# One shared key copy per head pair in a cross attention, and the routing of a mixture of experts in two groups of batches

## What was changed

In the cross attention the key buffer gets 32 more columns, with room for context keys on both sides, so that one copy of 128 partitions serves both heads; each head's scores read a stretch that starts at another column. The key buffer and the context keys change places in SBUF. In the last mixture the routing of batches 0, 1 and 2 is done in one pass at the end of the self attention (12 small matmuls for the logits instead of 4, the same chain of operations on rows three times as wide), and that of batch 3 in pieces between the products of batch 1. The logits, the exponential and the top two of batches 1 and 2 are gone from the mixture; a load of ScalarE's table with both functions is asked for ahead of the border's logarithm. In both gated parts one residual is added in the middle of a batch, and one addition is left at its end. The old body of `top2_b` is left out of the diff.

```diff
@@ -452,10 +452,10 @@
             x_prob = c(6 * KEYS).rearrange("p (s k) -> p s k", s=3)
             MAIN = (0, S)
             x_qq = c(2 * T).rearrange("p (a t) -> p a t", a=2)
-            x_kt = c(2 * KEYS).rearrange("p (a t) -> p a t", a=2)
+            x_kc = c(2 * KEYS)[:, 0:8 * B * S].rearrange("p (h n) -> p h n", h=8)
             x_vv = c(2 * 4 * XH * XD).rearrange("p (a k n) -> p a k n", a=2, k=4)
             x_vc = c(B * XH * XD).rearrange("p (b n) -> p b n", b=B)
-            x_kc = c(8 * B * S).rearrange("p (h n) -> p h n", h=8)
+            x_kt = c(2 * (T + 2 * S)).rearrange("p (a t) -> p a t", a=2)
             x_neg, x_sums, x_inv = stat[:, 0:4], stat[:, 4:8], stat[:, 8:12]
             ot_lo, ot_hi = cent, dev
 
@@ -637,7 +637,7 @@
                     for a in range(2):
                         for r in range(2):
                             i = e.matmul(ps[:, 2 * r + a, 0:XHALF], x_qq[64 * r:64 * r + 64, n % 2, q * 128:q * 128 + 128],
-                                         x_kt[64 * r:64 * r + 64, n % 2, a * XHALF:(a + 1) * XHALF], start=True, stop=True)
+                                         x_kt[64 * r:64 * r + 64, n % 2, S * (1 - r) + a * XHALF:S * (1 - r) + (a + 1) * XHALF], start=True, stop=True)
                             if a == 1:
                                 i.then_inc(sem("scored"), 1)
 
@@ -842,9 +842,7 @@
 
                 def k_read(n):
                     e.wait_ge(sem("bank7_written"), qk_before["k", n] + 1)
-                    for r in range(2):
-                        i = e.tensor_copy(x_kt[64 * r:64 * r + 64, n % 2, MAIN[r]:MAIN[r] + T], ps[64 * r:64 * r + 64, 7, :])
-                    i.then_inc(sem("bank7_read"), 1)
+                    e.tensor_copy(x_kt[:, n % 2, S:S + T], ps[:, 7, :]).then_inc(sem("bank7_read"), 1)
 
                 def pv_read(g):
                     e.wait_ge(sem("pv_done"), g + 1)
@@ -956,7 +954,7 @@
                     if n >= 2:
                         e.wait_ge(sem("scored"), (n - 1) * 8)
                     for r in range(2):
-                        at_ = T * (1 - r)
+                        at_ = (S + T) * (1 - r)
                         i = e.tensor_copy(x_kt[64 * r:64 * r + 64, n % 2, at_:at_ + S],
                                           x_kc[64 * r:64 * r + 64, hp, b * S:b * S + S])
                     i.then_inc(sem("ctx_keys"), 1)
@@ -2208,6 +2206,8 @@
                     i.then_inc(sem("b5_proj"), 1)
 
             def b5_context_dve(e, b, i):
+                if i == 1:
+                    link(e, e.tensor_tensor(x_aux[:, b, :], x_aux[:, b, :], x_cur[:, b, :], ALU.add))
                 if (b, i) == (1, 0):
                     e.wait_ge(sem("b5_proj"), 1)
                     link(e, e.tensor_scalar(kc, ps[:, 6, 0:B * S].rearrange("p (b s) -> p b s", b=B), v("c_bk"),
@@ -2285,8 +2285,7 @@
             a_ln = sem("b5_inv")
 
             def b4_total(e, b):
-                link(e, e.tensor_tensor(x_aux[:, b, :], ps[:, 4 + b % 2, :], x_aux[:, b, :], ALU.add))
-                return e.tensor_tensor(x_aux[:, b, :], x_aux[:, b, :], x_cur[:, b, :], ALU.add)
+                return e.tensor_tensor(x_aux[:, b, :], ps[:, 4 + b % 2, :], x_aux[:, b, :], ALU.add)
             gated("b4f", FC, FW, hn, [n.done(b) for b in range(B)],
                   lambda i: wt["wg"][:, i * FW:(i + 1) * FW], lambda i: wt["wu"][:, i * FW:(i + 1) * FW],
                   lambda i: wt["wd"][0:FW, i * 128:(i + 1) * 128], act4,
@@ -2547,7 +2546,11 @@
                     e.memset(w_pad, 0.0)
                     e.tensor_copy(sel_bf, wt["sel"])
                 if step == 262:
-                    top2_b(e, 0)
+                    top2_first(e, 0)
+                    top2_second(e, 0)
+                    top2_weights(e, 0)
+                    top2_split(e, 0)
+                    r_weights(e, 0)
                 if step == 280:
                     r_turned(e, 0)
             hn6 = dev
@@ -2563,25 +2566,30 @@
             w_pad = c(QB * 128).rearrange("p (q n) -> p q n", q=QB)
             w_T = c(T // 2).bitcast(BF16)
             sel_bf = c(E1 * 64).bitcast(BF16)
-            w_mid, w_rest = (c(QB * E1).rearrange("p (q e) -> p q e", q=QB) for _ in range(2))
-            w_part = c(3 * QB * E1 // 2).bitcast(BF16).rearrange("p (i q e) -> p i q e", i=3, q=QB)
-            r8 = [c(QB * E1).rearrange("p (q e) -> p q e", q=QB) for _ in range(6)]
-            r1 = [c(QB) for _ in range(8)]
+            ROUTED = ((0, 1, 2), (3,))
+            group_of = lambda b: b // 3
+            w_part = [c(3 * len(g) * QB * E1 // 2).bitcast(BF16).rearrange("p (i b q e) -> p i b q e", i=3, b=len(g), q=QB)
+                      for g in ROUTED]
+            assert c.at <= 20992
+            c.at = 25088
+            r8 = [c(3 * QB * E1) for _ in range(8)]
+            r1 = [c(3 * QB) for _ in range(8)]
+            assert c.at <= 26624
             sel = sel_bf.rearrange("p (e n) -> p e n", e=E1)
-            rank = v("tie_rank", 0, QB * E1).rearrange("p (q e) -> p q e", q=QB)
-
-            assert c.at <= 20992
 
             def spread_bank(b, ex):
                 return 6 if b == 0 and ex >= 2 else 6 + ex % 2
 
-            def r_logit(e, b):
-                e.wait_ge(f_normed, 5 * B + b + 1)
-                if b:
-                    e.wait_ge(sem("r_wide"), 8 * b)
-                for q in range(QB):
-                    i = e.matmul(ps[:, 6, q * E1:q * E1 + E1], hn6[:, b, q * 128:q * 128 + 128], wt["m_gate"],
-                                 start=True, stop=True)
+            def r_logit(e, g):
+                for b in ROUTED[g]:
+                    e.wait_ge(f_normed, 5 * B + b + 1)
+                if g:
+                    e.wait_ge(sem("r_wide"), 2 * E1)
+                for n_, b in enumerate(ROUTED[g]):
+                    for q in range(QB):
+                        at_ = (n_ * QB + q) * E1
+                        i = e.matmul(ps[:, 6, at_:at_ + E1], hn6[:, b, q * 128:q * 128 + 128], wt["m_gate"],
+                                     start=True, stop=True)
                 i.then_inc(sem("r_logit"), 1)
 
             def r_turn(e, b):
@@ -2594,13 +2602,16 @@
             def r_spread(e, b, ex):
                 n_ = b * E1 + ex
                 e.wait_ge(sem("r_turned"), b + 1)
+                if (b, ex) == (2, 0):
+                    e.wait_ge(sem("r_shift"), 2)
                 if ex >= 2:
                     e.wait_ge(sem("r_wide"), n_ - 1 if b else n_)
                 e.matmul(ps[:, spread_bank(b, ex), :], sel[:, ex, :], w_T, start=True, stop=True).then_inc(sem("r_spread"), 1)
 
-            def r_exp(e, b):
-                e.wait_ge(sem("r_shift"), b + 1)
-                e.activation(r8[0], r8[0], ACT.Exp).then_inc(sem("r_exp"), 1)
+            def r_exp(e, g):
+                w = len(ROUTED[g]) * QB * E1
+                e.wait_ge(sem("r_shift"), g + 1)
+                e.activation(r8[0][:, 0:w], r8[0][:, 0:w], ACT.Exp).then_inc(sem("r_exp"), 1)
 
             def r_wide(e, b, ex):
                 n_ = b * E1 + ex
@@ -2609,48 +2620,67 @@
                     e.wait_ge(sem("b6f_gated"), (b - 1) * E1 * C1)
                 e.copy(wide_w[b % 2][:, ex, :], ps[:, spread_bank(b, ex), :]).then_inc(sem("r_wide"), 1)
 
...
+            def r_views(g):
+                nq = len(ROUTED[g]) * QB
+                return ([x[:, 0:nq * E1].rearrange("p (q e) -> p q e", q=nq) for x in r8], [x[:, 0:nq] for x in r1],
+                        lambda x: x.unsqueeze(2).to_broadcast([128, nq, E1]))
+
+            def ranked(e, g, eq):
+                n_ = len(ROUTED[g])
+                link(e, e.tensor_tensor(eq.rearrange("p (b q) e -> p b (q e)", b=n_), eq.rearrange("p (b q) e -> p b (q e)", b=n_),
+                                        v("tie_rank", 0, QB * E1).unsqueeze(1).to_broadcast([128, n_, QB * E1]), ALU.mult))
+
+            def top2_a(e, g):
+                (pr, *_), one, bc = r_views(g)
+                lg = ps[:, 6, 0:len(ROUTED[g]) * QB * E1].rearrange("p (q e) -> p q e", e=E1)
+                e.wait_ge(sem("r_logit"), g + 1)
+                link(e, e.tensor_reduce(one[0], lg, AX.X, ALU.max))
+                e.tensor_tensor(pr, lg, bc(one[0]), ALU.subtract).then_inc(sem("r_shift"), 1)
+
+            def top2_first(e, g):
+                (pr, eq, sel1, *_), one, bc = r_views(g)
+                e.wait_ge(sem("r_exp"), g + 1)
+                link(e, e.tensor_reduce(one[1], pr, AX.X, ALU.add))
+                link(e, e.reciprocal(one[2], one[1]))
+                link(e, e.tensor_tensor(pr, pr, bc(one[2]), ALU.mult))
+
+                link(e, e.tensor_reduce(one[3], pr, AX.X, ALU.max))
+                link(e, e.tensor_tensor(eq, pr, bc(one[3]), ALU.is_equal))
+                ranked(e, g, eq)
+
+            def top2_second(e, g):
+                (pr, eq, sel1, p2, *_), one, bc = r_views(g)
+                link(e, e.tensor_reduce(one[4], eq, AX.X, ALU.max))
```

(60 more changed lines are left out.)

## What the kernel has to compute

```python
B, T, D = 4, 512, 128            # batches, tokens, width; the context has 32 tokens

def _L0_xattn_ref(image_embeds, latents, ln1_g, ln1_b, ln2_g, ln2_b, Wq, Wkv, Wo):
    x = layer_norm(image_embeds, ln1_g, ln1_b)
    l = layer_norm(latents, ln2_g, ln2_b)
    q = l @ Wq
    kv = jnp.concatenate([x, l], axis=1) @ Wkv
    k, v = jnp.split(kv, 2, axis=-1)
    ...
    w = jax.nn.softmax(jnp.einsum('bhqd,bhkd->bhqk', q * scale, k * scale), axis=-1)
    out = jnp.einsum('bhqk,bhkd->bhqd', w, v)
    ...

def _L1_attn_ref(...):
    ...
    ffn = jax.nn.silu(hn @ wg) * (hn @ wu) @ wd
    return h + ffn

def _L1_ffn_ref(...):
    ...
    logits = jnp.einsum('th,eh->te', h, gate_w)
    rprobs = jax.nn.softmax(logits.astype(jnp.float32), axis=-1)
    topw, topi = jax.lax.top_k(rprobs, TOPK)
    topw = topw / jnp.sum(topw, axis=-1, keepdims=True)
    wfull = jnp.zeros((T, E), jnp.float32).at[jnp.arange(T)[:, None], topi].set(topw)
    for e in range(E):
        g = jax.nn.silu(h @ w1.T) * (h @ w3.T)
        out = out + jnp.einsum('tf,hf->th', g, w2[e]) * wfull[:, e:e + 1]
    return x + out

    # outside, after every part:
    x = _layernorm(x + part(x), axis=-1)
```

## Where the time went without the edit

| what | before |
|---|---|
| time, median of 3 runs | 1871.17 us (1862.91 to 1871.95) |
| the profiled execution, its own time | 1868.16 us |
| its span | 1866.3 us |
| busy: PE, DVE, ACT, POOL | 89%, 70%, 51%, 16% |
| chain that ended last: PE, DVE, ACT | 70%, 19%, 5% |
| key copies of the cross attention (L846, DVE) | 64, of 689 ns |
| second residual addition of the mixture (L2710, DVE) | 4, of 692 ns |
| mean granted TensorE clock | 0.955 of full speed |

### Profiler output for the unedited kernel

How to read it: one execution, slowest core, us unless ns; L and a number is a source line. 1 busy time by engine, 2 the same in 40 slices (tenths; PEclk the granted TensorE clock), 3 DMA queues, 4 the chain that set the end, 5 groups by cost and what they waited for, 6 DMA issues and landing times.

```text
span 1866.3 us, 24996 instructions
## 1 busy us (share of the span) xinstructions
PE 1661.8 (89%) x8069; PEld 738.9 (40%) x8074; DVE 1301.3 (70%) x3076; ACT 955.6 (51%) x2060; POOL 303.2 (16%) x465
## 2 busy tenths in 40 slices
PE   7899999999999989999899988444897899999998
PEld 3345444444445432222244331222443455444443
DVE  7676776767667768888575578999666677744333
ACT  3565556646555526666633566333235355664323
POOL 1000000000000121121177200000000222124443
PEclk9999999999999989999999999777799799999999
DMA  4000000000000211230000000000100423000000
GB/s 190 1 1 1 1 1 1 1 1 1 1 1 4 71 40 40 72 115 2 2 0 1 1 0 1 1 1 1 68 0 16 135 67 83 4 2 1 1 0 22
DMA packets 19807, 44.37 MB, mean 24 GB/s; under 512 B 3872, under 2 KB 13024, under 8 KB 18912
## 3 DMA queue, kind: packets, MB, share of 16 engines
q1 hardware_dynamic: 19200, 42.39, 7.4%
q10 hardware_dynamic: 480, 0.39, 0.1%
HBM read 32.74 MB, written 9.44 MB: 23 GB/s over the span
## 4 chain that ended last, share of the span: by engine, by line
PE 70%; DVE 19%; ACT 5%; issue 4%; POOL 0%; DMA 0%; ACTq 0%; POOLq 0%; SPq 0%; DVEq 0%
PE ps L675 8%; PE ps L639 6%; PE ps L653 6%; PE ps L1228 5%; PE ps L1266 5%; PE ps L1114 5%; PE ps L1701 3%; PE ps L1702 3%; PE ps L1598 3%; PE ps L1614 3%; PE ps L596 3%; PE ps L1709 3%; DVE arena L2065 2%; PE ps L628 2%; DVE arena L2046 2%
## 5 line engine op out<-in xcount | busy, mean ns | idle before, releaser
L1392 DVE TENSOR_REDUCE stat<-ps 128x1 f32<-128x512 f32 (+3 forms) x512 | 279.2, 582 | 84.9 <-PE ps L1118 41.1
L1323 ACT ACTIVATE arena<-ps 128x512 f32<-128x512 f32 (+3 forms) x512 | 246.8, 515 | 152.3 <-PE ps L1266 83.1
L777 ACT ACTIVATE arena<-ps,stat 128x544 f32<-128x544 f32 x256 | 180.4, 710 | 211.0 <-DVE stat L826 211.0
L826 DVE TENSOR_REDUCE stat<-ps 128x1 f32<-128x544 f32 x256 | 173.6, 720 | 153.5 <-PE ps L639 152.7
L1266 PE MATMUL ps<-arena 75*128 75x512 bf16 (+1 forms) x480 | 163.3, 344 | 11.7 <-ACT arena L1323 9.5
L1114 PE MATMUL ps<-arena 72*128 72x128 bf16 (+1 forms) x480 | 163.1, 349 | 8.0 <-DVE stat L1392 7.7
L675 PE MATMUL ps<-arena 128*64 128x512 f32 (+1 forms) x640 | 159.9, 611 | 6.7 <-DVE arena L846 5.9
L639 PE MATMUL ps<-arena 64*128 64x272 f32 x1024 | 152.0, 416 | 5.9 <-ACT arena L777 5.2
L785 ACT COPY arena<-ps 128x512 f32<-128x512 f32 x256 | 137.2, 593 | 16.5 <-PE ps L653 16.4
L653 PEld LDWEIGHTS ps<-wA_sb,arena 128*128 128x128 f32 x1024 | 115.9, 142 | 70.1 <-issue 68.9
L653 PE MATMUL ps<-wA_sb,arena 128*128 128x128 f32 x1024 | 139.2, 280 | 0.0
(11 more groups left out here) (393 smaller groups left out, 2816.0 us busy)
## 6 DMA issues: line engine op xcount, KB each, us to landing
arena<-b_parts SPq DMA_DIRECT2D x180, 96.0 KB
b_parts<-arena SPq DMA_DIRECT2D x64, 128.0 KB, 1.8
reg<-wM_dram SPq DMA_DIRECT2D x1, 3072.0 KB, 10.3
reg<-wB_dram SPq DMA_DIRECT2D x1, 2048.0 KB, 11.5
reg<-wM_dram SPq DMA_DIRECT2D x1, 2048.0 KB, 16.1
reg<-wD_dram SPq DMA_DIRECT2D x1, 1817.0 KB, 9.2
wF_sb<-wF_dram SPq DMA_DIRECT2D x1, 1476.0 KB, 19.3
reg<-b_parts SPq DMA_DIRECT2D x12, 96.0 KB
```

The source lines that it names most:

```text
L777: e.activation(prob_of(P, r).rearrange("p (a k) -> p a k", a=2), score_banks(r), ACT.Exp, bias=x_neg[:, at_:at_ + 1], accum_out=x_sums[:, ...
L826: e.tensor_reduce(x_neg[:, n % 4:n % 4 + 1], score_banks(r), AX.XY, ALU.max, negate=True).then_inc(sem("max_done"), 1)
L1323: e.activation(p_t[:, m % 8, q0:T], ps[:, S1 + m % S2, q0:T], ACT.Exp).then_inc(exp_done, 1)
L1392: e.tensor_reduce(nm[:, G % 2, u // 4, u % 4:u % 4 + 1], ps[:, step % S1, 0:keys(u)], AX.X, ALU.max, negate=True).then_inc(max_done, 1)
```

## Measured

New time over old: 0.9881, so faster.

The changed kernel takes 1844.93 us (median of 6 runs, 1843.81 to 1850.93) against 1868.91 us before (6 runs): a ratio of 0.9881, with a 95% interval of 0.9861 to 0.99. It is faster by 24 us, inside the range of 1844 to 1862 us and at its fast end.

The account below looks back on a forecast made before the run. Both places were taken as bound by chains across engines with little TensorE idle time. Gains of 10.5 + 9.5 - 2 + 1.4, about 19 us, gave 1852 us, range 1844 to 1862 us.

Parts of the forecast that it names:

- the key copy in the cross attention: Cross attention, fourth steps: one 128-partition copy replaces two, taking 0.31 to 0.36 us off each of 32 head pairs, 10 to 11 us.
- TensorE's wait for the copy: Cross attention, fourth step: the value projection waits behind the key copies; 0.31 to 0.36 us comes off each head pair.
- the 0.31 us of the maximum: Cross attention, fourth step: key copies make the maximum start 1.53 us after the scores, not 1.22 us, so 0.31 us late.
- the waits for the top two: Mixture: the turning of the weights waits 4.5 us for the top two, three times in all; that should go.
- two of three groups of logits: Mixture: two of three logit groups leave, each of about 1 us.
- the table loads: Mixture, batch 0: two of ScalarE's 1.28 us loads go with the exponential, one more with the early load; part of 3 to 4 us.
- the slow matmuls of batch 0: Mixture, batch 0: after idling 1.73 us TensorE takes 1.92 us for a matmul pair, mostly 1.02 us; part of 3 to 4 us.
- The border's cost: Border before the mixture: pays about 2 us for eight more small matmuls and some mostly idle VectorE time.
- The early residuals: End of each gated part: residuals added early give 0.7 us each, 1.4 us in all.
- The two large terms: Cross attention's key copy, 10.5 us in the sum, and the mixture's routing, 9.5 us in the sum.

## Afterwards

### Why the prediction was right

**The main cause: the key copy in the cross attention.** The forecast was that one copy of 128 partitions takes as long as one of 64, and that 0.31 to 0.36 us of each head pair's fourth step go, 10 to 11 us. The copies measure 691 ns (128 x 512) and 689 ns (64 x 512, two of them before). That a copy goes by elements per partition agrees with the Trainium skill, VectorE: DVE Perf Modes, "Why `tensor_reduce` can't reduce along partition axis", which has each of the 128 lanes as a pipeline of its own. The stage went from 600.7 to 585.6 us. Its fourth steps alone, in sum, went from 167.9 to 154.4 us, and with the two copies put back into the new buffer they went to 168.2 us and the kernel from 1844.93 to 1858.97 us. So 13.5 of the 24 us are shown to be this copy's length.

**The size was low, and not the same in every step.** The forecast took 0.31 us (how late the maximum started) to 0.36 us (how long TensorE stood idle for the copy, ahead of the value projection) off each of the 32 head pairs. It was 0.43 us on average, but from nothing to 0.83 us by step. In 12 of the 31 steps measured TensorE has a value projection behind the copy. It began 1.55 us after the scores before the change and begins 1.12 us after them now, and TensorE goes on from there to the next scores without a gap, so these steps are 0.44 us shorter, 5.2 us in all. Of the 0.69 us that each copy lost, the rest had lain beside the scores. The maximum doesn't end these steps: the second exponential is over 0.85 us before the next scores. In five steps TensorE needs nothing of the copy and was never idle; their maximum starts 0.31 us earlier as well, and they take 4.12 us before and after. The forecast had counted them in. In three the copy stands late in the step and the products with the values wait for it: the full 0.70 us each. In eight, other matmuls wait for the copy, 0.18 to 0.83 us each. In the last three the copy starts late enough that the scores waited 0.26 us for the exponentials: 0.55 us each. So TensorE's wait for the copy was read rightly; the 0.31 us of the maximum was worth nothing in the five steps that show it alone. That a flat sum over all head pairs came within 3 us is partly luck.

Another 1.55 us of the stage, one step of batch 3 that went from 7.87 to 6.32 us, came with a granted clock of 0.78 before and 1.00 in this trace, and not from the change: of the four other traces with the one copy, three have it at 7.6 to 7.9 us.

**VectorE's load was not the point.** The change takes 22 us off VectorE in this stage. A multiplication of 0.67 us added in 24 of the 32 head pairs, behind the scaling of the probabilities, cost nothing in 21 of them. In two it pushed the key copy back, and in one the next step's maximum, as VectorE had no gap there; these three cost 0.7 us each.

**The mixture: 12.1 us, not 9.5.** The forecast had the waits for the top two (4.5 us), two of three groups of logits, and the table loads and the slow matmuls of batch 0. Its sum came near with a wrong step in it: it took TensorE's wait to be that of the turning of the weights for weights not yet there. With batch 3's top two in one run on VectorE, long before anyone needs it, TensorE lost 1.9 us all the same, because the products of the experts stood behind 6.0 us of short operations. The three such runs of the kernel before made their steps 5.7 us longer than the steps are now; cutting batch 3's run into four pieces is worth 1.9 us of that. The logits and the table loads made 1.9 us in batch 0, of which one load by itself is 1.27 us (measured by taking the early load away), and 0.8 us in batch 2.

The Trainium skill, ScalarE: Activation LUTs, "What ACT_TABLE_LOAD costs", gives 1283 ns for the load and about 1380 ns more for a drain. The traces agree on the load (1.28 us); of the drain they show nothing, since the step grew by 1.27 us.

The remaining 3.5 us of the mixture are two steps that ran at a granted clock of 0.72 and 0.79 before and at 1.00 after. The forecast had the one in batch 0 and missed the one in batch 2, which is most of its shortfall. All six traces of the changed kernel and its variants have these two steps at 2.66 and 2.58 us, but there is one trace of the kernel before, so it isn't shown that the change took these two falls away. What brings the clock down stays open: in batch 1 of the kernel before the same idle of 1.69 us, with the same work around it, did not, nor did 1.97 us with the second table load put back.

**The border's cost was right.** The forecast was about 2 us for eight more small matmuls. From the last scores of the second cross attention to the mixture's first gate matmul it went from 231.7 to 233.5 us, 1.8 us. That stretch alone would not show it, since it took 230.2 to 235.1 us in the traces with the same border. The small matmuls do: from the first's start to the last's end 1.01 us before and 2.79 to 2.80 us in all six traces with the change. VectorE's wait for TensorE at that place went from 0.75 to 2.54 us; the wider operations (0.26 us against 0.19 us) lie where VectorE waits anyway.

**The early residuals gave nothing, not 1.4 us.** The forecast took the last of two additions in a row for the end of the path. From the last down projection to the last scaled batch it is 10.17 us with one addition there, and 10.17 us with both put back. The norm's chain starts with batch 0's square on ScalarE, which waits for a matmul that stands behind the down projection in TensorE's queue, and goes through four batches; the last batch's sum, with both additions at the end, is ready 1.8 us before its turn. From the feed-forward's last matmuls to the second cross attention's first scores it is 4.6 us either way.

**How near it was.** The two large terms were 3.0 and 2.6 us too small, the residuals 1.4 us too large, and the time came out within 1 us of the fast end of the range. Of the 22.9 us between the two traces 5.0 us lie in three steps that ran at a lower granted clock in the trace before, of which the forecast had one.

**What is not the change:** the first scores came 1.8 us later in the trace after, behind the loads at the start.

### What to carry to other kernels

An engine's saved time counts only where an operation of it ends last for someone. Here 0.69 us of copying saved was worth 0.44 us where TensorE's projection stood behind it, 0.70 us where the products did, and nothing where only a maximum 0.31 us late did; and 0.7 us added in a gap cost nothing. So sort the steps by what waits in them before multiplying one step's gain by their number. A row of many short operations on an engine that also feeds a pipeline stops that pipeline whoever waits for the row's result; cut it into pieces between the pipeline's own operations. Before moving the last operation of a stage out of its end, look which batch the next stage waits for: with a norm that goes through four batches in turn, it isn't the last.

### What the runs showed of the hardware

**The same idle, two clocks.** One step of batch 3 of the cross attention has 2.13 us of idle TensorE in it in both traces, and ran at a granted clock of 0.78 before:

```profile
556.70:564.50 7.80, 5.67 (x22) 3.32 (x21) 4.80 (x9) 2.79 (x7) 0.00 (x0) 0.78 0.00 0
```

and at 1.00 after:

```profile
545.50:551.80 6.30, 4.17 (x22) 2.30 (x21) 4.83 (x9) 2.74 (x7) 0.00 (x0) 1.00 0.00 0
```

Three steps of that batch moved between 6.3 and 7.9 us from kernel to kernel with no pattern that follows the edits. Such steps, up to 1.5 us each, are of the size of the differences between runs of one kernel (1843.81 to 1850.93 us), so an effect of 2 us is better read from the lengths of its steps than from the time.

**Some short operations on VectorE are held while GpSimd works.** In the kernel after:

```profile
1714.11 0.18 DVE L2653 TENSOR_REDUCE arena<-arena 128x4 f32<-128x32 f32 x1
1714.28 1.27 POOL L1744 TENSOR_TENSOR arena<-arena 128x512 f32<-128x512 f32 x1 [1.52 <-DVE arena L1730]
1714.33 1.26 DVE L2654 TENSOR_TENSOR arena<-arena 128x32 f32<-128x32 f32 x1
1715.62 0.19 DVE L2656 SCALAR_TENSOR_TENSOR arena<-arena 128x32 f32<-128x32 f32 x1
```

The comparison of 128 x 32, which takes 0.19 us elsewhere, took 1.26 us and ended with GpSimd's multiplication. The one run of the top two meets it once (1.12 us), the four pieces meet it four times (1.12 to 1.26 us), and still fit between the products. The Trainium skill, GPSIMD Engine Reference, "1. Specifications", has the two engines share SBUF interfaces, with contention for VectorE's operations of two SBUF inputs or in a 2-port perf mode; the trace agrees for this one, with two SBUF inputs. A cast with one input was held as well, for 1.14 us; in which mode it ran no trace here shows. A reduction and a subtraction of the same 128 x 32 that read PSUM (L2637, L2638) took 0.19 us each beside GpSimd's multiplication.

**One set of tables, two loads.** Without the early load, a logarithm and an exponential behind it loaded a table each (two of 1.28 us), with it one served both. The Trainium skill, ScalarE: Activation LUTs, "Table sets: the hidden batching unit", counts one load for that pair; here that held only with the set named ahead.
